# Unit 1 of each head scaled into the DMA's sum by ScalarE, behind row 5, instead of by GpSimd

### What is the reference?

```python
scores = jnp.einsum('bhqd,bhkd->bhqk', q, k) / jnp.sqrt(jnp.float32(D_HEAD))
probs = jax.nn.softmax(scores, axis=-1)
values = jnp.einsum('bhqk,bhkd->bhkd', probs, v)
```

### What does the change do?

The first odd unit of a head is scaled by ScalarE, behind the exponentials of row 5, directly into `dma_sum`. GpSimd scales the other odd units as before, and the first DMA add of a head (unit 3) waits for ScalarE's scaling of unit 1 as well. The semaphores are counted anew.

```diff
--- before.py
+++ after.py
@@ -59,8 +59,9 @@
     BY_DMA = [1, 3, 5, 7, 9, 11, 13]
     BY_PE = [14, 15]
     BY_ACT_LAST, BY_DMA_LAST, BY_PE_LAST = BY_ACT[:6], BY_DMA[:6], [12, 13, 14, 15]
-    SCALES = len(BY_ACT)
-    ADDS = SCALES - 1
+    SCALED_BY_ACT = [0, 2, 1, 4, 6, 8, 10, 12]
+    SCALED_BY_POOL = BY_DMA[1:]
+    ADDS = len(BY_ACT) - 1
     RING = 8
 
     def by_act(h):
@@ -68,6 +69,12 @@
 
     def by_dma(h):
         return BY_DMA_LAST if h == LAST else BY_DMA
+
+    def act_scales(h, u):
+        return len(SCALED_BY_ACT) * h + SCALED_BY_ACT.index(u) + 1
+
+    def pool_scales(h, u):
+        return len(SCALED_BY_POOL) * h + SCALED_BY_POOL.index(u) + 1
 
     def ring_pair(h, r, j):
         return (2 * r + j + (1 if h == 0 or r > SUM_SLOT else 0)) % PAIRS
@@ -501,24 +508,23 @@
                                quantised[:, :, 0:width].bitcast(F32)).then_inc(quantised_stored, 16)
 
             def scale_unit(h, u):
-                i = BY_DMA.index(u)
                 pool.wait_ge(rinv_ready, sums_of_pair(h, u))
-                if i == 0:
-                    need(pool, dma_sum_read, h)
                 rows = probs[:, buffer(h, u), :]
-                pool.tensor_scalar(rows if i else dma_sum[:, :], rows, rinv[:, u % RING:u % RING + 1], 1.0,
+                pool.tensor_scalar(rows, rows, rinv[:, u % RING:u % RING + 1], 1.0,
                                    ALU.mult, ALU.mult).then_inc(pool_scaled, 1)
 
             def add_by_dma(h, u):
                 i = BY_DMA.index(u)
-                pool.wait_ge(pool_scaled, SCALES * h + i + 1)
-                if i > 1:
+                pool.wait_ge(pool_scaled, pool_scales(h, u))
+                if i == 1:
+                    pool.wait_ge(act_scaled, act_scales(h, BY_DMA[0]))
+                else:
                     pool.wait_ge(dma_added, 16 * (ADDS * h + i - 1))
                 pool.dma_start(dma_sum[:, :], probs[:, buffer(h, u), :], accum_op=ALU.add).then_inc(dma_added, 16)
 
             def add_scaled(h, u):
                 i = BY_ACT.index(u)
-                pool.wait_ge(act_scaled, SCALES * h + i + 1)
+                pool.wait_ge(act_scaled, act_scales(h, u))
                 need(pool, pool_added, ADDS * h + i - 1)
                 pool.tensor_tensor(pool_sum[:, :], probs[:, buffer(h, u), :], pool_sum[:, :], ALU.add).then_inc(pool_added, 1)
 
@@ -548,13 +554,12 @@
                     pool.wait_ge(thresholds, 2)
                 if 0 < h < LAST:
                     quantise(h)
-                for u in by_dma(h):
+                for u in by_dma(h)[1:]:
                     scale_unit(h, u)
                     if u == BY_DMA[1]:
                         later_weights(h)
-                    if u != BY_DMA[0]:
-                        add_by_dma(h, u)
-                        add_scaled(h, u - 1)
+                    add_by_dma(h, u)
+                    add_scaled(h, u - 1)
                 if h < LAST:
                     add_sums(h)
 
@@ -1035,10 +1040,8 @@
                 g, u = divmod(n, UNITS)
                 if u in BY_PE:
                     act.wait_ge(c_added, len(BY_PE) * g + BY_PE.index(u) + 1)
-                elif u == BY_ACT[0]:
-                    act.wait_ge(act_scaled, SCALES * g + 1)
-                elif u == BY_DMA[0]:
-                    act.wait_ge(pool_scaled, SCALES * g + 1)
+                elif u in (BY_ACT[0], BY_DMA[0]):
+                    act.wait_ge(act_scaled, act_scales(g, u))
                 elif u in BY_ACT:
                     act.wait_ge(pool_added, ADDS * g + BY_ACT.index(u))
                 else:
@@ -1056,9 +1059,11 @@
                 act.wait_ge(rinv_ready, sums_of_pair(h, u))
                 if u == BY_ACT[0]:
                     need(act, sums_joined, h)
+                if u == BY_DMA[0]:
+                    need(act, dma_sum_read, h)
                 rows = probs[:, buffer(h, u), :]
-                act.activation(rows if u else pool_sum[:, :], rows, ACT.Copy,
-                               scale=rinv[:, u % RING:u % RING + 1]).then_inc(act_scaled, 1)
+                scaled = {BY_ACT[0]: pool_sum[:, :], BY_DMA[0]: dma_sum[:, :]}.get(u, rows)
+                act.activation(scaled, rows, ACT.Copy, scale=rinv[:, u % RING:u % RING + 1]).then_inc(act_scaled, 1)
 
             def copy_row(h, bank):
                 if h < LAST:
@@ -1097,6 +1102,8 @@
                         scale_unit(h, 2)
                     if r == 6 and inner:
                         product("v", h - 1, 1)
+                    if r == 5:
+                        scale_unit(h, 1)
                     if r == 6:
                         scale_unit(h, 4)
                     if r == 7:
```

### What did one profiled run look like?

How to read it: one execution, slowest core, us unless ns; L and a number is a source line. 1 busy time by engine, 2 the same in 40 slices (tenths; PEclk the granted TensorE clock), 3 DMA queues, 4 the chain that set the end, 5 groups by cost and what they waited for, 6 DMA issues and landing times.

```text
span 1256.7 us, 18367 instructions
## 1 busy us (share of the span) xinstructions
PE 1230.3 (98%) x6320; PEld 1002.2 (80%) x6320; DVE 1012.3 (81%) x2244; ACT 974.6 (78%) x1505; POOL 1063.7 (85%) x662
## 2 busy tenths in 40 slices
PE   8889999999999999999999999999999999898998
PEld 7677878788787878787887878787878877687998
DVE  6878888788887888887888879887878888687453
ACT  6787888787888878887878778787878788684664
POOL 5599989899988989888989998899989998684664
PEclk9999999999999999999999999999999999999999
DMA  4473727365463627454564636264544636464001
GB/s 118 102 155 67 146 53 149 75 128 105 99 131 66 135 51 149 82 123 101 107 122 87 134 67 142 53 147 76 128 101 94 134 81 122 94 150 143 9 26 35
DMA packets 69797, 128.45 MB, mean 102 GB/s; under 512 B 34700, under 2 KB 55052, under 8 KB 57032
## 3 DMA queue, kind: packets, MB, share of 16 engines
q0 software_dynamic: 14800, 103.82, 40.4%
q1 hardware_dynamic: 54904, 23.46, 7.2%
HBM read 21.23 MB, written 6.41 MB: 22 GB/s over the span
## 4 chain that ended last, share of the span: by engine, by line
POOL 49%; DMA 27%; PE 14%; issue 7%; DVE 2%; ACT 1%; POOLq 0%; DVEq 0%
DMA dma_sum<-probs 26%; POOL pool_sum L523 18%; PE ps_s L639 9%; POOL probs L509 8%; POOL dma_sum L528 5%; PE ps_x L639 4%; POOL dma_sum L517 3%; POOL dma_sum L509 2%; POOL tmp L486 1%; POOL tmp L485 1%; POOL tmp L488 1%; POOL tmp L492 1%; POOL quantised L498 1%; POOL tmp L490 1%; POOL wv_lo L443 1%
## 5 line engine op out<-in xcount | busy, mean ns | idle before, releaser
L1286 DVE TENSOR_REDUCE qmax<-ps_s 128x1 f32<-128x512 f32 x1024 | 684.8, 686 | 156.0 <-PE ps_s L639 155.0
L1051 ACT ACTIVATE probs<-ps_s,negmax 128x1024 f32<-128x1024 f32 x512 | 567.2, 1115 | 213.4 <-DVE negmax L1290 213.3
L523 POOL TENSOR_TENSOR pool_sum<-probs,pool_sum 128x2048 f32<-128x2048 f32 x95 | 466.0, 4905 | 6.1 <-ACT probs L1060 6.1
L639 PE MATMUL ps_s<-k_hi,q_hi 128*128 128x512 f32 x1024 | 408.4, 399 | 10.0 <-ACT probs L1051 10.0
L639 PE MATMUL ps_s<-k_lo,q_hi 128*128 128x512 f32 x1024 | 400.2, 391 | 0.0
L639 PE MATMUL ps_s<-k_hi,q_lo 128*128 128x512 f32 x1024 | 399.8, 390 | 0.0
L639 PEld LDWEIGHTS ps_s<-k_hi,q_hi 128*128 128x128 f32 x1024 | 192.4, 188 | 78.2 <-ACT probs L1051 33.8
L639 PEld LDWEIGHTS ps_s<-k_hi,q_lo 128*128 128x128 f32 x1024 | 192.5, 188 | 42.1
L639 PEld LDWEIGHTS ps_s<-k_lo,q_hi 128*128 128x128 f32 x1024 | 192.7, 188 | 35.5
L509 POOL TENSOR_SCALAR probs<-probs,rinv 128x2048 f32<-128x2048 f32 x95 | 209.9, 2209 | 5.0 <-DVE rinv L1301 4.9
L1060 ACT ACTIVATE probs<-probs,rinv 128x2048 f32<-128x2048 f32 x95 | 190.8, 2009 | 0.0
(11 more groups left out here) (190 smaller groups left out, 1940.5 us busy)
## 6 DMA issues: line engine op xcount, KB each, us to landing
dma_sum<-probs POOLq DMA_DIRECT2D x95, 1024.0 KB, 7.0
w_quantised<-quantised POOLq DMA_DIRECT2D x12, 296.0 KB, 2.8
acc<-in_x SPq DMA_DIRECT2D x4, 512.0 KB, 5.6
wq_raw<-in_w_qk SPq DMA_DIRECT2D x16, 128.0 KB, 2.5
wk_raw<-in_w_qk SPq DMA_DIRECT2D x16, 128.0 KB, 2.8
wv_raw<-in_w_v SPq DMA_DIRECT2D x16, 128.0 KB, 7.7
wo_raw<-in_w_o SPq DMA_DIRECT2D x16, 128.0 KB, 7.4
ffn_raw<-in_w SPq DMA_DIRECT2D x8, 256.0 KB, 3.2
```

The lines of the kernel that those rows point to most:

```text
L523: pool.tensor_tensor(pool_sum[:, :], probs[:, buffer(h, u), :], pool_sum[:, :], ALU.add).then_inc(pool_added, 1)
L639: ins = pe.matmul(ps, a, b, start=first and i == 0, stop=last and i == n - 1)
L1051: act.activation(probs[:, buffer(h, r), j * PAIR:(j + 1) * PAIR], score_pair(h, r, j), ACT.Exp, bias=negmax[:, r % 2:r % 2 + 1], scale=1.0 ...
L1286: dve.tensor_reduce(qmax[:, r % 2, bank:bank + 1], score_bank(h, r, bank), AX_X, ALU.max).then_inc(qmax_done, 1)
```

### How fast was the old version?

| what | value |
|---|---|
| median time | 1257.77 us |
| profiled execution: time, span | 1258.45 us, 1256.7 us |
| TensorE (PE) busy | 1230.3 us (98%) |
| GpSimd (POOL) busy | 1063.7 us (85%) |
| VectorE (DVE) busy | 1012.3 us (81%) |
| ScalarE (ACT) busy | 974.6 us (78%) |
| scaling by GpSimd into `probs` / by ScalarE into `probs` | 95 of 2209 ns / 95 of 2009 ns |
| accumulating DMA, issue to landing (median) | 95, 7.0 us each |

### What did the forecast say?

TensorE was taken to set the pace within a head, with GpSimd holding it up only at the last head's start. 1257.8 + 2.8 + 0.7 = 1261.3 us, range 1257.6 to 1264.5.

### Faster or slower?

The edit hardly moved the run time (+0.37%).

The changed kernel took 1262.29 us (median of 20 runs, 1259.66 to 1264.11); the kernel before, run beside it, 1256.92 us (20 runs, 1254.44 to 1260.52). The ratio is 1.0037, 95% interval 1.0028 to 1.0046: slower by 0.37%, or 4.7 us of 1257 (3.5 to 5.8); the two medians alone differ by 5.4 us. The profiled execution of the changed kernel took 1260.07 us, so it belongs to its faster executions, while the profiled one of the kernel before (1258.45 us) belongs to the slower half of its own. Their difference of 1.6 us therefore says little by itself; the stages have to be compared.

The account below looks back on a forecast made before the run.

Parts of the forecast that it names:

- The 0.19 us per head: Behind row 5, ScalarE's added scaling starts row 6 at 537.42 instead of 537.23; 0.19 us more in 15 heads, 2.8 us.
- GpSimd's gain doesn't reach the stall: Before the last head: GpSimd's first DMA add must wait for ScalarE, until about 12.0 us behind c_row; 11.9 already before.
- So the 4.9 us stay: Start of the last head: TensorE's hold-up by GpSimd's split weights stays 4.9 us, give or take one.
- The 0.7 us behind the last scores: Last head: later DMAs follow some 2 us later; the last, with about 2.3 us spare, may delay TensorE, 0.7 us average.
- The strongest way to the other side: Last head's weights ready some 3 us sooner, row 6's delay absorbed: about 1255 us; chance of faster 0.12.

### Why was the prediction right, and where it was off?

The prediction was slower, 1261.3 us, from 2.8 us within the heads, nothing at the gap before the last head, and 0.7 us behind the last scores. The changed kernel took 1262.29 us, 0.37% above the 1256.92 us of the kernel before in the same set of runs, that is 4.7 us (3.5 to 5.8) where 3.5 were forecast.

**Main cause.** The scaling is put behind row 5 of each head, where ScalarE stood idle for 1.57 us, about 1.7 us from start to start, and it needs 1.9. Row 6 starts 0.19 us later (11.62 us instead of 11.43 behind the c_row copy, ScalarE's copy in row 3 that marks each head), from there to row 7 ScalarE has no slack, and TensorE, which sets the pace, waits 0.59 us instead of 0.41. The time of a head rises from 69.39 to 69.60 us. With the gap before the last head removed from both kernels, by splitting the last value weights earlier, the change cost 3.3 us (1254.09 to 1257.39 us); a pass of the same size behind row 5, in kernels that leave unit 1 out of the sum, so that GpSimd is relieved of it and doesn't wait for ScalarE's scaling of it, cost 3.1 us (1254.14 to 1257.21). A ScalarE pass of the same size behind row 13, where ScalarE had stood idle for 2.19 us, cost nothing (ratio 0.9993, interval 0.9984 to 1.0002). Row 5 is most of the 4.7 us.

**The 0.19 us per head: right.** 2.8 us forecast, 3.1 to 3.3 measured. Two instruction starts in one head gave it, because the starts repeat from head to head: the time from copy to copy varied by no more than 0.3 us.

**"GpSimd's gain doesn't reach the stall": right in mechanism.** The first DMA add of a head, which now waits for ScalarE's scaling, was said to go out 12.0 us behind c_row, whatever GpSimd saves; it went out at 12.3 us in every head from the third on, with GpSimd waiting 0.6 to 3.8 us for ScalarE, and 9.3 us in the last head. With both engines' loads as in the changed kernel, but this wait left out (and unit 1 left out of the sum), GpSimd's first add in the head before the last went out 5.3 us behind c_row, the gap shrank from 2.96 to 0.68 us, and the kernel took 1257.21 us, ratio 1.0001 instead of 1.0037.

**"So the 4.9 us stay", entered as zero in the sum: the step that was mis-sized.** The 4.9 us are what the head with TensorE's stall took beyond the others, where the last head's value products wait for GpSimd to split their weights (3.2 us of waiting, and by an estimate from the two traces about 1.6 us of a lower clock behind it). For the changed kernel the size holds: with the split made earlier, so that the stall is gone, it took 4.9 us less (1262.29 to 1257.39, from two sets of runs). For the kernel before it seems too large: the same edit saved 3.6 us (ratio 0.9971, 2.1 to 5.2), which points to runs that pay less than 4.9 us on the average, and the change adds the rest. The measured 4.7 us leave 1.4 us above the 3.3 us of row 5; with 3.5 to 5.8 for the first number, this term lies above zero but is known only roughly.

How the kernel before comes to pay less is argued, not shown. The 4.9 us were read from one execution of 1258.45 us, slower than the median. Of the 20 runs of the kernel before 9 took under 1256 us, down to 1254.44, and the kernel in which GpSimd was relieved and the gap was 0.76 us took 1254.14; so in some runs of the kernel before GpSimd was probably further ahead and the gap short. No such run was traced: in the traces of the kernel before, and of it with the pass behind row 13, the gap was 3.19 and 3.39 us. The one trace of a kernel with GpSimd's full work and a short gap (0.68 us) is that with the pass behind row 5. The changed kernel can't run ahead so, as its first add is tied to 12.3 us, and no run of it came below 1259.66 us.

The granted clock has a part in this that is not shown either. In the trace of the kernel before it was 0.50 behind the gap of 3.19 us, and the head took 4.9 us more than the others; in that of the changed kernel it was 1.00 behind 2.96 us, and the head took 3.0 us more. The changed kernel's runs lie in two clusters, 7 at 1259.7 to 1260.7 us with a mean granted clock of 0.998 to 0.999, among them the traced one, and 11 at 1262.2 us and more with 0.996 to 0.997. That would fit a lower clock behind the gap in the 11, but none of them was traced, and the mean doesn't say where it was lower: in three other traces it fell to about 0.5 at 10 to 12 us of the run.

**The 0.7 us behind the last scores: wrong, by overstating it.** The first DMA add of the last head did move from 3.5 to 12.3 us behind c_row, as was said, and the second went out 1.9 us later (20.1 instead of 18.2), as was said. But the others, the last among them, went out only 0.9 us later (the last at 43.4 us instead of 42.6): in the kernel before the third had waited 1.28 us more for a DMA to land, in the changed one none of them waited for a DMA. TensorE read the sums without waiting for them. From the c_row copy to the last one it took 54.95 us instead of 54.75, the 0.2 us of row 5 again. That the sum came near the measured time is in part luck: the 0.7 us that didn't come made up for part of what the other two terms lacked, 0.5 us at row 5 and 1.4 us at the gap.

**The strongest way to the other side** was that GpSimd's relief shortens the gap and row 6's delay is absorbed. The first half holds only without the tie (1254.14 us, ratio 0.998, with the relief alone), the second not at all: the pass behind row 5 cost 3.1 us there too.

What the chain of waits of the kernel before suggests, 76% GpSimd and its DMAs, would have been the wrong ground: 2 us less for GpSimd in each head, with no wait added, were worth 2.5 us of the whole (1.3 to 3.8). The Trainium skill, "Perfetto Trace Analysis", section "Optimization Strategy", has one look for the gaps on the engine that one optimises for and ask what blocks it there; TensorE's one long wait of 3.19 us and its short one of 0.41 us per head, read in that way, carried this prediction.

### What carries over to other kernels?

Moved work is priced by the slack at its new place, instruction by instruction: 1.9 us cost 0.2 us per head where the engine had been idle for 1.57 us, and nothing where it had been idle for 2.19 us. A new wait can cancel the relief that it comes with: an engine made lighter by 2 us and then tied to a later event of another engine gained next to nothing here (the gap was 2.96 us instead of 3.19), and can't run ahead any more. Where the runs of a kernel spread over 6 us, one profile may show one case of a stall and not its average; look for the wait that varies before an "unchanged" is written beside it.

### What did the runs show of the hardware?

A single idle stretch of TensorE of 3.19 us was followed by a granted clock of 0.50 in the profile of the kernel before, one of 3.39 us by 0.50 with the pass behind row 13, and one of 2.96 us by 1.00 in that of the changed kernel; with the gap gone (earlier split) the clock was 1.00 there. The length of the last gap alone doesn't tell it: near the start of the run the clock fell to 0.50 or 0.52 (10 to 12 us) behind idle stretches of 1.4 to 2.1 us in three traces (the pass behind row 5, and both kernels with the earlier split), and stayed at 1.00 behind one of 1.10 us in the kernel before.

A chain of waits can change hands altogether by one wait: 49% GpSimd and 27% DMA before, 94% TensorE with the earlier split, at nearly the same busy times (GpSimd 1063.7 and 1063.5 us, TensorE 1230.3 and 1229.1).
